# Attention over two float32r parts, two heads in the array's row halves, stacks sent SBUF to SBUF

## The diff under test

The stacks hold two float32r parts and three products of them in 48 rows (50 with the maxima). The first head of a pair lies in rows 0 to 63 of the array, the second in rows 64 to 127. Each part is sent from SBUF straight into the stacks by six DMAs of 64 partitions, each into its 16 rows, and its next use of the buffer waits for that. Attention starts when the projections' block ends, and waits for each chunk's stacks as it comes to them; its items are ordered chunk by chunk. A step of `S` forms two heads' scores in one two-bank tile, of which there are two, and ScalarE takes both in one instruction of up to 1024 columns. Of three steps' worth of `M`, two form both heads in a two-bank tile (`both`), reduced in one instruction, and the third forms its heads one after the other in one bank (`one`). The causal mask of the maxima is added by 64-row matmuls. The weights come transposed or permuted from the host, so the `W` steps fall away, and the Hadamard matrix is made during the projections.

```diff
-Q_PARTS = (0, 1, 2, 0, 1, 0)
-K_PARTS = (2, 1, 0, 1, 0, 0)
...
-Q_RUNS = ((0, 0, 3), (3, 0, 2), (5, 0, 1))
-K_RUNS = ((0, 0, 3), (3, 1, 2), (5, 2, 1))
...
+HALF = 64
+PAIRS = HEADS // 2
+PG = GH // 2
+Q_PARTS = (0, 1, 0)
+K_PARTS = (0, 0, 1)
...
-STACK_IN = 16 * 2 * len(Q_RUNS)
...
+NU = 2 * KD
+UP = PAIRS // KD
+SENDS = 2 * len(Q_PARTS)
+SENT = 16 * SENDS
...
-def send(engine, n, parts, scratch, stored):
+def send(sp, n, qs, ks, part, sent):
 
     c, u = divmod(n, NU)
-    engine.dma_start(scratch[u // KD, :, P * (u % KD):P * (u % KD) + P, CH * c:CH * c + CH].rearrange("a p n -> p a n"),
-                     parts(n)).then_inc(stored[n % SLOTS], 16)
-
...
-def load_stack(sp, m, qs, ks, scratch, stored, stacked):
...
-    for block0, part0, n in Q_RUNS if u < KD else K_RUNS:
-        rows = slice(DH * block0, DH * (block0 + n))
-        sp.dma_start(qs[rows, c, :, :] if u < KD else ks[rows, :, CH * c:CH * c + CH],
-                     scratch[u // KD, part0:part0 + n, :, CH * c:CH * c + CH]
-                     .rearrange("a (d h) n -> (a d) h n", d=DH)).then_inc(stacked[c], 16)
+    pairs = slice(UP * (u // 2), UP * (u // 2) + UP)
+    for block, which in enumerate(K_PARTS if u % 2 else Q_PARTS):
+        for b in range(2):
+            rows = slice(HALF * b + DH * block, HALF * b + DH * block + DH)
+            dst = ks[rows, pairs, CH * c:CH * c + CH] if u % 2 else qs[rows, c, pairs, :]
+            sp.dma_start(dst.bitcast(fp32), part[HALF * b:HALF * b + HALF, which, :]).then_inc(sent[u], 16)
...
             @block.sync
             def _(sp):
-                for r in range(2):
-                    sp.dma_start(ks[KS + r:KS + r + 1, :, :].rearrange("p h (b n) -> p (h b) n", n=CH),
-                                 ones[64 * r:64 * r + 64, :]).then_inc(g["ones_in"], 16)
-                for n in range(SENT_EARLY):
-                    if n % KD == 1 and n >= 3:
-                        load_stack(sp, n - 3, qs, ks, scratch, stored, stacked)
-                    sp.wait_ge(g["parts_done"], n + 1)
-                    send(sp, n, parts, scratch, stored)
-                sp.wait_ge(g["ones_in"], 32)
+                for b in range(2):
+                    for r in range(KS, KM):
+                        at = HALF * b + r
+                        sp.dma_start(ks[at:at + 1, :, :].rearrange("p a (b n) -> p (a b) n", n=P).bitcast(fp32),
+                                     ones[:]).then_inc(g["ones_in"], 16)
+                for which, table in enumerate((c0["identb"], c0["causal"])):
+                    for half in range(2):
+                        for b in range(2):
+                            sp.dma_start(c0["masks"][HALF * b:HALF * b + HALF, which, half, :], table[HALF * half:HALF * half + HALF, :])\
+                                .then_inc(g["masks_in"], 16)
+                for n in range(NU * NCH):
+                    sp.wait_ge(g["part_low"], n + 1)
+                    send(sp, n, qs, ks, parts[n % NU], sent)
+                sp.wait_ge(g["ones_in"], 16 * 2 * (KM - KS))
+                sp.wait_ge(g["masks_in"], 16 * 8)
...
+                        if u < NU:
+                            if c:
+                                act.wait_ge(sent[u], SENT * c)
+                            nc.scalar.copy(parts[u][:, 0, :].bitcast(fp32r), unit[u][:]).then_inc(g["part_high"], 1)
...
-                        nc.gpsimd.tensor_tensor(parts(n)[:, lie(n, 2), :], rest[:, n % 2, :], parts(n)[:, lie(n, 1), :],
-                                                ALU.subtract).then_inc(g["parts_done"], 1)
...
-                        if n >= 2:
-                            dve.wait_ge(g["parts_done"], n - 1)
-                        nc.vector.tensor_tensor(rest[:, n % 2, :], unit[u][:], parts(n)[:, lie(n, 0), :],
-                                                ALU.subtract).then_inc(g["rest_done"], 1)
+                        dve.wait_ge(g["part_high"], NU * c + u + 1)
+                        nc.vector.tensor_tensor(parts[u][:, 1, :].bitcast(fp32r), unit[u][:], parts[u][:, 0, :], ALU.subtract)\
+                            .then_inc(g["part_low"], 1)
...
-ITEMS = [(group, c) for group in range(NG) for c in (range(NCH) if group < NG - 1 else reversed(range(NCH)))]
-
-PIECES = [(i, qb, j, k0, min(CH, P * (qb + 1) - k0)) for i, (_, c) in enumerate(ITEMS)
-          for qb in range(TPC * c, TPC * c + TPC) for j in range(GH) for k0 in range(0, P * (qb + 1), CH)]
+ITEMS = [(group, c) for c in range(NCH) for group in range(NG)]
+
+PIECES = [(i, qb, a, k0, min(CH, P * (qb + 1) - k0)) for i, (_, c) in enumerate(ITEMS)
+          for qb in range(TPC * c, TPC * c + TPC) for a in range(PG) for k0 in range(0, P * (qb + 1), CH)]
...
-ST_BANKS = 3
-MAX_BANKS = 4
-P_SLOTS = 12
-ROWS_IN = 16 * 2
-LEAD = 64 * CH
+TILES_S = PG * len(QUADS)
+
+STEPS = []
+for _t in range(0, len(PIECES), 3):
+    STEPS.append((_t, (0, 1)))
+    if _t + 1 < len(PIECES):
+        STEPS.append((_t + 1, (0,)))
+    if _t + 2 < len(PIECES):
+        STEPS.append((_t + 2, (0, 1)))
+    if _t + 1 < len(PIECES):
+        STEPS.append((_t + 1, (1,)))
+LAST_STEP = {PIECES[p][0]: n for n, (p, _) in sorted(enumerate(STEPS), key=lambda s: PIECES[s[1][0]][0])}
+FIRST_STEP = {PIECES[p][0]: n for n, (p, _) in reversed(list(enumerate(STEPS)))}
+S_BUFS = 2
+P_SLOTS = 6
+ROWS_IN = 16 * 4
...
-    mparts = sb("mparts", [P, 2 * GH * TPC], bf16)
-    tmp = sb("had_tmp", [P, P])
-    mrow = sb("mrow", [32, P], bf16)
-    probs = sb("probs", [P, P_SLOTS, CH])
+    ident, masks = t["ident"], t["masks"]
+    mx = [sb(f"mx{i}", [P, 2, PG, TPC, NCH]) for i in range(2)]
+    mtmp = sb("mtmp", [P, GH * TPC])
+    mparts = sb("mparts", [P, 2 * GH * TPC])
+    mrow = sb("mrow", [2 * GH * TPC, P])
+    probs = sb("probs", [P, P_SLOTS, 2, CH])
...
-    smax = [ctx.enter_context(nc.psum_tensor(f"smax{i}", [P, CH], fp32)) for i in range(MAX_BANKS)]
-    st = [ctx.enter_context(nc.psum_tensor(f"st{i}", [P, CH], fp32)) for i in range(ST_BANKS)]
+    both = ctx.enter_context(nc.psum_tensor("both", [P, 2, CH], fp32))
+    one = ctx.enter_context(nc.psum_tensor("one", [P, CH], fp32))
+    st = [ctx.enter_context(nc.psum_tensor(f"st{i}", [P, 2, CH], fp32)) for i in range(S_BUFS)]
     ops = ctx.enter_context(nc.psum_tensor("ops", [P, CH], fp32))
...
+                        pe.wait_ge(g["smax_read"], frees[o])
                     if o[0] == "M":
-                        i, qb, j, k0, nk = PIECES[o[1]]
+                        p_, heads = STEPS[o[1]]
+                        i, qb, a, k0, nk = PIECES[p_]
                         group, c = ITEMS[i]
-                        if group == 0 and o[1] == FIRST_PIECE[i]:
-                            pe.wait_ge(stacked[c], STACK_IN)
+                        pair = PG * group + a
+                        if group % 2 == 0 and o[1] == FIRST_STEP[i]:
+                            for u in range(group, group + 2):
+                                pe.wait_ge(sent[u], SENT * (c + 1))
                         masked = k0 + nk == P * (qb + 1)
-                        last = nc.tensor.matmul(bank[:, 0:nk], qs[0:KS, c, GH * group + j, P * (qb % TPC):P * (qb % TPC) + P],
-                                                ks[0:KS, GH * group + j, k0:k0 + nk], start=True, stop=not masked)
+                        banks = {b: both[:, b, :] if len(heads) == 2 else one[:] for b in heads}
+                        for b in heads:
+                            rows = slice(HALF * b, HALF * b + KS)
+                            last = nc.tensor.matmul(banks[b][:, 0:nk], qs[rows, c, pair, P * (qb % TPC):P * (qb % TPC) + P],
+                                                    ks[rows, pair, k0:k0 + nk], start=True, stop=not masked)
                         if masked:
-                            last = nc.tensor.matmul(bank[:, nk - P:nk], identb[:], causal[:], start=False, stop=True)
...
+                            for half in range(2):
+                                for b in heads:
+                                    rows = slice(HALF * b, HALF * b + HALF)
+                                    last = nc.tensor.matmul(banks[b][:, nk - P:nk], masks[rows, 0, half, :], masks[rows, 1, half, :],
+                                                            start=False, stop=(half == 1))
...
-                    nc.tensor.matmul(st[use % ST_BANKS][:, 0:nq], ks[0:KM, head, P * kb:P * kb + P],
-                                     qs[0:KM, c, head, q0:CH], start=True, stop=True).then_inc(g["score_done"], 1)
+                    for b in range(2):
+                        rows = slice(HALF * b, HALF * b + KM)
+                        last = nc.tensor.matmul(st[use % S_BUFS][:, b, 0:nq], ks[rows, pair, P * kb:P * kb + P],
+                                                qs[rows, c, pair, q0:CH], start=True, stop=True)
...
-                    nc.scalar.activation(probs[:, u % P_SLOTS, 0:nq], st[st_at[o] % ST_BANKS][:, 0:nq], ACT.Exp,
+                    t_ = o[1]
```

(177 more changed lines are left out.)

354 lines of the change are left out of this document (126 added, 228 removed).

## The computation

```python
def attn_a(x):                                   # causal, 16 heads, d_head 16, s = 2048
    q, k, v = split_heads(x @ w_q), split_heads(x @ w_k), split_heads(x @ w_v)
    scores = einsum('bhqd,bhkd->bhqk', q, k) / sqrt(16)
    probs = softmax(where(causal, scores, -inf), axis=-1)
    return merge(einsum('bhqk,bhkd->bhqd', probs, v)) @ w_o
x = x + attn_a(layernorm(x))
x = x + ffn(layernorm(x))      # Hadamard transforms, up and gate 256->1024, silu, down 1024->256
x = x + attn_b(layernorm(x))   # batch 2048, sequence length 1: only its v and out weights matter
x = x + ffn(layernorm(x))
```

## Where the time went without the edit

| stage or engine | before |
|---|---|
| profiled execution, its span | 923.2 us |
| the three timed runs | 923.71, 926.37, 926.38 us |
| first matmul of attention | starts at 95.79 us |
| TensorE matmul, whole span | busy 828.0 us (90%) |
| VectorE, whole span | busy 557.5 us (60%) |
| ScalarE, whole span | busy 438.5 us (47%) |
| DMA queue q1 | 20.07 MB in 24576 packets |
| TensorE idle ahead of its first matmul of attention | 24.4 us |

### Profiler output for the unedited kernel

How to read it: one execution, slowest core, us unless ns; L and a number is a source line. 1 busy time by engine, 2 the same in 40 slices (tenths; PEclk the granted TensorE clock), 3 DMA queues, 4 the chain that set the end, 5 groups by cost and what they waited for, 6 DMA issues and landing times. The chain is left out here.

```text
span 923.2 us, 14130 instructions
## 1 busy us (share of the span) xinstructions
PE 828.0 (90%) x5086; PEld 488.9 (53%) x5086; DVE 557.5 (60%) x1135; ACT 438.5 (47%) x874; POOL 199.6 (22%) x384
## 2 busy tenths in 40 slices
PE   2780688899999999999999998989999987999997
PEld 1670223333333333333333334678788876888887
DVE  3440676898989789998978623952344422234432
ACT  2441026466677676767676783532413223241331
POOL 2341011010121103110101033022424222242322
PEclk9896678899999999999999998999999997999999
DMA  4799990000000000000040300000000000000000
GB/s 114 162 156 182 165 179 2 1 1 2 1 2 1 1 1 2 1 1 2 1 149 13 104 1 1 0 1 1 0 2 1 23 12 14 1 0 1 1 23 23
DMA packets 34213, 31.21 MB, mean 34 GB/s; under 512 B 5472, under 2 KB 33888, under 8 KB 34144
## 3 DMA queue, kind: packets, MB, share of 16 engines
q1 hardware_dynamic: 24576, 20.07, 11.8%
q10 hardware_dynamic: 9568, 10.23, 4.2%
HBM read 21.64 MB, written 8.39 MB: 33 GB/s over the span
## 5 line engine op out<-in xcount | busy, mean ns | idle before, releaser
L619 ACT ACTIVATE probs<-st 128x512 f32<-128x512 f32 (+3 forms) x640 | 294.1, 539 | 171.5 <-PE st L573 170.2
L655 DVE TENSOR_REDUCE mx<-smax 128x1 f32<-128x512 f32 (+3 forms) x640 | 346.0, 602 | 48.6 <-PE smax L542 27.7
L573 PE MATMUL st<-qs,ks 98*128 98x512 bf16 (+3 forms) x640 | 205.2, 358 | 10.6 <-DMA qs<-mrow 9.6
L542 PE MATMUL smax<-ks,qs 96*128 96x512 bf16 (+3 forms) x640 | 206.2, 362 | 5.1 <-DVE mx L655 4.6
L718 POOL TENSOR_SCALAR_AFFINE_SELECT probs<-probs 128x128 f32<-128x128 f32 x256 | 72.8, 294 | 409.5 <-ACT probs L619 404.5
L587 PE MATMUL ops<-probs,v_aug 128*17 128x512 f32 (+3 forms) x1280 | 148.0, 535 | 0.7 <-POOL probs L718 0.7
L573 PEld LDWEIGHTS st<-qs,ks 98*128 98x128 bf16 x640 | 57.6, 99 | 149.9 <-ACT probs L619 105.9
L1014 PE MATMUL gate<-lxT,ug 128*128 128x512 f32 x384 | 102.1, 401 | 13.5 <-issue 7.4
L1130 DVE SCALAR_TENSOR_TENSOR prod<-up,gain,silu 128x512 f32<-128x512 f32 x64 | 47.4, 749 | 101.5 <-PE up L1014 101.5
L1072 ACT ACTIVATE silu<-gate,gain 128x512 f32<-128x512 f32 x64 | 44.1, 690 | 128.4 <-PE gate L1014 128.4
L1092 POOL TENSOR_TENSOR mid<-prod,mid 128x512 fp32r<-128x512 f32 x64 | 82.8, 1294 | 102.4 <-ACT mid L1058 102.4
(11 more groups left out here) (125 smaller groups left out, 524.4 us busy)
## 6 DMA issues: line engine op xcount, KB each, us to landing
qk_parts<-o_all SPq DMA_DIRECT2D x8, 384.0 KB, 11.8
qs<-qk_parts SPq DMA_DIRECT2D x4, 768.0 KB, 8.3
ks<-qk_parts SPq DMA_DIRECT2D x3, 768.0 KB, 8.1
qs<-qk_parts SPq DMA_DIRECT2D x4, 512.0 KB, 10.7
resid<-in_L_attn_a_x_dram ACTq DMA_DIRECT2D x4, 512.0 KB, 4.0
out_dram<-resid SPq DMA_DIRECT2D x4, 512.0 KB, 2.9
qk_parts<-lent_parts SPq DMA_DIRECT2D x4, 384.0 KB, 11.2
ks<-qk_parts SPq DMA_DIRECT2D x3, 512.0 KB, 10.3
```

The costliest lines, as they stand in the source:

```text
L542: last = nc.tensor.matmul(bank[:, 0:nk], qs[0:KS, c, GH * group + j, P * (qb % TPC):P * (qb % TPC) + P], ks[0:KS, GH * group + j, k0:k0 + ...
L573: nc.tensor.matmul(st[use % ST_BANKS][:, 0:nq], ks[0:KM, head, P * kb:P * kb + P], qs[0:KM, c, head, q0:CH], start=True, stop=True).then_i ...
L619: nc.scalar.activation(probs[:, u % P_SLOTS, 0:nq], st[st_at[o] % ST_BANKS][:, 0:nq], ACT.Exp, scale=DH ** -0.5).then_inc(g["exp_done"], 1)
L655: nc.vector.reduce_max(mx[:, j, qb % TPC, k0 // CH:k0 // CH + 1], smax[n % MAX_BANKS][:, 0:nk], AX.X)\
```

## Timing with the edit

Change in run time: +8.7%.

The changed kernel is slower: 1005.57 us (median of four runs, 1003.68 to 1007.57) against 925.04 us, a ratio of 1.087 with a 95% interval of 1.085 to 1.090. The profiled execution took 1005.8 us against 923.2.

The account below looks back on a forecast made before the run. TensorE bounded attention before; VectorE would bound it after, at about 375 us against 471, plus 35 us of stalls: 410, a gain of about 60. Sum: 926 - 60 - 3 = 863 us, between 820 and 910.

Parts of the forecast that it names:

- 35 us of stalls: In attention: TensorE serves two engines in fixed order with fewer buffers, adding 35 us to about 375, making 410 us.
- A pair costs about one matmul: In attention's score passes: with both row halves working together, a pair of heads costs about one matmul instead of two.
- its sentence on the slower side: Halves taking turns or exposed float32r weight loads stretch attention by some 25 us, to about 950 us; chance of slower 0.09.
- TensorE loses a third of its work: In attention: TensorE loses roughly a third of its work, even with heavier weight loads and more mask matmuls.
- Two banks at once save 105 ns on a pair: VectorE's score reductions in attention: reading two banks at once saves about 105 ns on two thirds of the pairs.
- The floor of 325 us: VectorE's reductions in attention: some 325 us remain of 346.0 after the two-bank saving.
- A tail of 25 us: End of attention: the last exponentials run alone for 25 us, counted within attention's about 375 us.
- 3 us from an earlier start: Ahead of attention: smaller stacks allow a start some 8 us earlier; only 3 us counted, as first maxima queue behind sends.

## Afterwards

### Why the prediction was wrong

It forecast 863 us, a gain of about 60; the kernel lost 80.5 us (1005.57 against 925.04).

**The main cause.** The step that failed is that TensorE would get a third lighter and VectorE would then set the pace, with 35 us of stalls on top of its own work. TensorE stayed the engine that the others wait for: VectorE was idle 110.5 us ahead of its reductions of maxima, against 48.6 before. Two heads as float32r halves cost TensorE 0.34 us a step, not one matmul's 0.21, and with the new banks and order it and the other engines wait for each other by turns, with pauses of TensorE at the ends of items. It worked at half its clock for 218 of the 539 us of attention, against 39 of 468 before, and there a step costs 0.59 us.

The kernel lost 52.3 us in the stretch where maxima are formed, 18.5 in the tail behind it and 12.7 ahead of attention. The first loss took two things together, the dear float32r step and the new banks with their planner: taking either away removes nearly all of it. With the stacks in bf16, and banks and plan kept, the kernel took 944.90 us and that stretch shrank by 46; with the single banks and the planner of before, and float32r kept, it took 963.65 us and the stretch shrank by 50. So it came back to 430 and 426 us, close to the 424 before the change. The hoped-for gain appeared in neither, with VectorE busy some 360 us of that stretch in every version.

**"A pair costs about one matmul."** Half right. The halves run together: two matmuls of about 0.5 us took 0.50 us between them. What was left out is the weights: at full clock a float32r load of 128 columns took 183 ns, a bf16 one of the same size 93, and the step was 0.34 us with the one and 0.23 with the other. The prediction named exposed loads only in its sentence on the slower side, with 950 us. The Trainium skill, page "TensorE: Matmul & The Clock Gate", section "Weight-path perf modes", says that fast weight loading is for loads of 128 weights that aren't float32 and about twice as fast as measured there; the two loads here, both of 128 columns, agree, 93 against 183 ns, with float32r on the slow side.

**"TensorE loses a third of its work."** By the steps it would have lost a fifth on score pairs at full clock (0.34 against 2 x 0.21). In the trace its busy time in attention rose from 446 to 479 us, with the pair at 0.59 us wherever the clock was at half. Even with bf16 stacks it was busy 370 us of the stretch with maxima, against 406 before the change: a tenth less, not a third.

**"Two banks at once save 105 ns on a pair."** By this VectorE's reductions would have fallen from 346 to some 325 us. For reads that follow each other at once the size was about right: a reduction of 1024 columns with the next one right behind it took 1.14 us from start to start (281.07 to 282.21), against 2 x 639 ns before (339 reductions of 512 columns kept VectorE busy 216.6 us).

```profile
281.07 1.23 DVE L582 TENSOR_REDUCE mx<-both 128x2 f32<-128x1024 f32 x1
282.21 0.68 DVE L585 TENSOR_REDUCE mx<-one 128x1 f32<-128x512 f32 x1
```

In all, though, VectorE was busy 345.4 us with instructions on the maxima, against 349.9 before: 4.5 us saved, not some 21. A likely reason is that it stood idle more often ahead of a read, and then the 1223 or 686 ns of that read overlap with no read before; no run shows this by itself. With all banks single again it was busy 348.1 us. The floor of 325 us that the sum stood on wasn't there.

**"35 us of stalls."** The prediction added them to VectorE's work, and its sum knew no clock. Split by granted clock, from 150 us to the last maxima VectorE was busy 0.83 of 300 us at full clock and 0.63 of 137 at half. At 0.83 throughout its 335 us would have taken 404, so the slow stretches cost about 33 of 437 us by this estimate. The rest of the difference from the 372 us before is a VectorE less busy even at full clock (0.83, before 0.88), and 9 us of its work that the later start had moved behind the mark at 150 us. No run shows the 33 us by itself: filler matmuls brought the clock from 0.84 to 0.91 and to 0.96, and the stretch took 431 and 436 us, but the fillers also took TensorE's time.

**"A tail of 25 us."** So long the last exponentials were to run alone. It was 63 us, after 44.5 before, and ScalarE alone was busy 29.70 us of it. The last item now is the heaviest, with no maxima or weight transposes beside it; TensorE's granted clock was 0.56 on average and VectorE did 2.13 us of work. Here the clock is the shown cause of 15 us: one filler pair behind each score step raised it to 0.93, and the tail took 48 us. More work, less time. Why it stays above 25 us at that clock wasn't tried.

**"3 us from an earlier start."** The smaller stacks were to let attention start earlier; it started 12.7 us later. A chunk's parts may be overwritten only when sent, and ScalarE waited 31.2 and 24.0 us for such sends, as the changed kernel's waits from 20 to 108 us show:

```profile
ACT o_all L169 <- DMA ks<-o_all: 31.2, 6, 6.6
...
ACT o_all L169 <- DMA qs<-o_all: 24.0, 5, 5.6
```

The sum had let them move at the 174 GB/s of the kernel before; they moved at 140, with the DMA engines full. With half the bytes, in bf16, the start came 16.7 us earlier and before that of the old kernel.

**What stays open.** Single banks for the maxima alone gave back 15 us (990.55 us), for the scores alone 3 (1002.16 us), all of them with the old planner 42. How much of the remaining 24 is the planner's order and how much the two together wasn't tried. Nor do the runs show what the half clock costs by itself where maxima are formed, or what the order of items chunk by chunk, which puts the heaviest item last, costs the tail.

### What to carry to other kernels

When an engine is busy 99% of the time and its neighbour 87%, as here before the change, making the first one lighter buys about the difference at most, and only if the second is fed without a pause; count the refill (wake, weight load, matmul) against the time that the neighbour takes for what it still holds. Work out a step from start to start with its weight load in its own type, since a half-height float32r load is hardly shorter than a full one (at full clock 183 ns for 48 rows, 188 to 191 for the 128 of the layers). If TensorE is to be relieved, ask what clock it will keep: a lightened TensorE that pauses between items can be slower than a full one.

### What the runs showed of the hardware

- TensorE given more work finished earlier: 991.34 us with 153 filler pairs, 1005.57 without. At half clock the tail's loop of one value step and two score steps took 3.75 us (614.29 to 618.04), at full clock, with two filler pairs in it, 2.60 us (600.82 to 603.42).

The changed kernel's tail, then the one with filler:

```profile
614.29 1.91 PE L539 MATMUL ops<-probs,v_aug 128*17 128x512 f32 x8 [0.69 <-ACT probs L560]
616.13 1.22 PE L525 MATMUL st<-qs,ks 50*128 50x512 f32 x4
618.04 1.91 PE L539 MATMUL ops<-probs,v_aug 128*17 128x512 f32 x8 [0.69 <-ACT probs L560]
```

```profile
600.82 1.05 PE L560 MATMUL ops<-probs,v_aug 128*17 128x512 f32 x8 [0.40 <-ACT probs L581]
...
603.42 1.05 PE L560 MATMUL ops<-probs,v_aug 128*17 128x512 f32 x8 [0.42 <-ACT probs L581]
```

- The half clock outlasts its occasion. In the tail TensorE was busy 43.05 of 55 us and stayed at 0.51; from 451 to 468 us it was busy 16.83 of 17 us at half clock before it was back at 1.00. The Trainium skill, page "TensorE: Matmul & The Clock Gate", section "A second HAM failure mode: psum-queue depth-cycling", tells of a kernel whose TensorE idles briefly between groups as it cycles through banks, and whose clock swings between its two levels; the trace agrees: from 437 us on TensorE paused for VectorE between banks of maxima, its clock fell to 0.50, and 218 us of attention in all lay at the lower level.
- From 60 to 100 us, with the DMA engines full in both kernels, sends from SBUF to SBUF in 2 KB rows ran at 140 GB/s and the old route through DRAM at 174.
